# Reordered attention tails, one group's norm and GELU's table on ScalarE, and layer 3 in five units

### What is the reference?

```python
x = L0(x)                                   # a stencil update of x, [16, 128, 128] f32
# L1, and L2 in the same form with its own norm, mask and exact gelu:
x  = x + (softmax(q k^T + bias) v) @ Wo + bo
h  = layernorm(x) * g2 + beta2
x  = x + gelu(h @ W1 + b1) @ W2 + b2        # L1: gelu is z * sigmoid(1.702 z)
# L2 ends with a gate per batch element, x2 being its feed-forward result:
x  = x_in + gate * (x2 - x_in)
# L3:
pooled   = x.mean(axis=1)
base     = sigmoid(relu(pooled @ w1.T + b1) @ w2.T + b2)
strength = base * sigmoid(safety_score)
response = (x @ basis) @ basis.T[:, :R] @ resp_w.T + resp_b + safety_bias
out      = x + strength * response
```

### What was edited?

In both attention tails TensorE turns groups 0 and 1 of the context ahead of the transposes of unit NU-3, projects group 0 ahead of unit NU-2's transposes, and does the last `pv` ahead of group 2's projection; ScalarE takes the copies for the projections ahead of exponentials and PSUM copies, and its last Gram-Schmidt norm comes after the PSUM copy of unit NU-2. ScalarE then loads GELU's table and normalizes group 0, which VectorE did before. The buffer `cT` moves out of the region of the scores.

In the second feed-forward VectorE first forms `V * gate + X` for each group and later makes the new x straight from PSUM with one operation per batch element. Layer 3 runs in five units of 4, 4, 4, 2 and 2 batch elements; the last `down` signals after its second and its fourth element, and the layer-3 work of units 1 to 3 is placed between its elements. Each unit has its own store and semaphore. `evac`, `gate1`, `hidden`, `gate2` and `gate` of layer 3 (the first and the last two not shown in full) take a unit's size in place of 4.

```diff
+UNITS = ((0, 4), (4, 4), (8, 4), (12, 2), (14, 2))
...
-        cT = work(1024, 2, GW)
+        cT = within(bias_flat, 1024, 2, GW)
...
-        yS = work(6144, 2, GB, D)
...
+        def z_of(i):
+            n = UNITS[i][1]
+            at = n * (i // NG)
+            return zS[:, min(i, 3) % 2, at:at + n, :]
...
-            for g in range(NG):
-                sp.wait_ge(r_o, g + 1)
-                if g >= 1:
-                    sp.wait_ge(r_out, 16 * g)
-                sp.dma_start(out[GB * g:GB * g + GB].rearrange("b s d -> s b d"), zS[:, g % 2, :, :]).then_inc(r_out, 16)
-            sp.wait_ge(r_out, 16 * NG)
+            for i, (b, n) in enumerate(UNITS):
+                sp.wait_ge(r_o, i + 1)
+                sp.dma_start(out[b:b + n].rearrange("b s d -> s b d"), z_of(i)).then_inc(r_out[i], 16)
+            for i in range(NUN):
+                sp.wait_ge(r_out[i], 16)
...
             def residual(l, g):
                 grp = slice(GB * g, GB * g + GB)
-                pool.wait_ge(m_n, NG * l + g // 2 * 2 + 2)
+                pool.wait_ge(p_first, 2 + l + 1)
+                pool.wait_ge(m_n, (NG - 1) * l + g // 2 * 2 + 1)
...
-                transposes(NU - 3)
-                pv(NU - 4)
                 pe.wait_ge(a_add, 2 * NU * (l + 1))
                 turn_context(l, 0)
                 turn_context(l, 1)
+                transposes(NU - 3)
+                pv(NU - 4)
                 back(B - 3)
+                out_projection(l, 0)
                 transposes(NU - 2)
-                out_projection(l, 0)
                 pv(NU - 3)
                 out_projection(l, 1)
                 transposes(NU - 1)
                 turn_context(l, 2)
                 pv(NU - 2)
                 back(B - 2)
+                pv(NU - 1)
                 out_projection(l, 2)
-                pv(NU - 1)
                 back(B - 1)
...
                 def turn(g):
                     n = NG * l + g + 1
-                    pe.wait_ge(m_n, n)
+                    pe.wait_ge(*((p_first, 2 + l + 1) if g == 0 else (m_n, n - 1 - l)))
...
                     pe.wait_ge(m_g, NF * n)
-                    if g >= 2:
+                    if l == 0 and g >= 2:
                         pe.wait_ge(m_t, n - 2)
+                    if l and g >= 2:
+                        pe.wait_ge(m_x, g - 1)
                     for j in range(GB):
+                        bank, at = 6 + g % 2, j
+                        if l and g == NG - 1 and j >= 2:
+                            bank, at = 6, j - 2
+                            if j == 2:
+                                pe.wait_ge(m_x, NG - 1)
                         for f in range(NF):
-                            ins = mm(P[:, 6 + g % 2, D * j:D * j + D], gT[g % 2][:, f, D * j:D * j + D], W2[:, l, f, :],
+                            ins = mm(P[:, bank, D * at:D * at + D], gT[g % 2][:, f, D * j:D * j + D], W2[:, l, f, :],
                                      start=(f == 0), stop=(f == NF - 1))
+                        if l and g == NG - 1 and j == 1:
+                            ins.then_inc(m_y, 1)
                         if between and j < GB - 1:
                             between(j)
                     ins.then_inc(m_y, 1)
...
                 def last_between(j):
                     if j == 0:
                         gate2(0)
+                        response(1)
+                        gate1(1)
                     elif j == 1:
-                        gate1(1)
-                        response(1)
-                    else:
                         gate2(1)
                         turn_out(2)
+                    else:
+                        gate1(2)
+                        response(2)
+                        turn_out(3)
+                        gate2(2)
                 if l:
                     gate1(0)
                     response(0)
                     down(NG - 1, last_between)
-                    gate1(2)
-                    response(2)
-                    gate2(2)
-                    turn_out(3)
                     gate1(3)
                     response(3)
+                    turn_out(4)
                     gate2(3)
+                    gate1(4)
+                    response(4)
+                    gate2(4)
                 else:
                     down(NG - 1, lambda j: turn_normed(1, j) if j < 2 else None)
...
+            def turn_out(i):
+                b, n = UNITS[i]
+                pe.wait_ge(m_x, i + 1)
+                pe.wait_ge(*((r_hT, i - 1) if i >= 2 else (m_hT, 2 * NG)))
+                for j in range(n):
+                    ins = tr(P[:, i % 2, D * j:D * j + D], X[:, b + j, :], ident)
...
-            def response(g):
-                par = g % 2
+            def gate1(i):
+                n = UNITS[i][1]
+                pe.wait_ge(r_hT, i + 1)
+                pe.wait_ge(*((r_ba, i - 1) if i >= 2 else (m_g, 2 * NF * NG)))
+                mm(P[0:R, 4 + i % 2, 8:8 + n], W1T[:, :], pl[:, i % 2, 0:n], start=True, stop=True).then_inc(r_g1, 1)
...
+            def response(i):
+                par, n = i % 2, UNITS[i][1]
+                pe.wait_ge(r_hT, i + 1)
                 pe.wait_ge(rm_dve, 5)
-                pe.wait_ge(*((r_t, g - 1) if g >= 2 else (m_g, 2 * NF * NG)))
-                for j in range(GB):
+                pe.wait_ge(*((r_t, i - 1) if i >= 2 else (m_g, 2 * NF * NG)))
+                for j in range(n):
                     ins = mm(P[:, 2 + par, D * j:D * j + D], cT[:, par, D * j:D * j + D], RM[:, :], start=True, stop=True)
...
-                    gs_norm_of(GS * l + b)
+                    if b < B - 1:
+                        gs_norm_of(GS * l + b)
                     evac(2 * b - 2)
+                out_projection(l, 0)
                 exps(NU - 2)
+                out_projection(l, 1)
                 evac(NU - 3)
-                out_projection(l, 0)
-                out_projection(l, 1)
                 exps(NU - 1)
                 evac(NU - 2)
+                gs_norm_of(GS * l + B - 1)
                 evac(NU - 1)
                 out_projection(l, 2)
                 rstd_of(3 + 2 * l, 0)
+                act.preload_act_table_set("gelu_and_others" if l else "gelu_apprx_sigmoid_and_others")
+                act.wait_ge(p_mean, 2 + l)
+                normed_here(cS, V if l else X, 0)
...
+            def evac(i):
+                act.wait_ge(r_T, i + 1)
+                if i >= 2:
+                    act.wait_ge(r_m, i - 1)
+                    act.wait_ge(r_g1, i - 1)
+                for j in range(UNITS[i][1]):
+                    ins = af(cT[:, i % 2, D * j:D * j + D], P[:, i % 2, D * j:D * j + D], ACT.Copy, accum_out=pl[:, i % 2, j:j + 1])
                 ins.then_inc(r_hT, 1)
...
             gate(1)
             evac(2)
             hidden(2)
+            evac(3)
             gate(2)
-            evac(3)
             hidden(3)
+            evac(4)
             gate(3)
+            hidden(4)
+            gate(4)
...
-                mean_of(3 + 2 * l, 0)
+                mean_of(3 + 2 * l, 0, to_act=True)
                 copy_ctx(B - 1)
-                normed(cS, x1, 0, m_n)
                 row_sums(B - 1)
                 context(B - 1)
+                dve.wait_ge(p_mean, 2 + l)
                 normed(cS, x1, 1, m_n)
                 out_projection(l, 2)
...
+                if l:
+                    old_plus_gated(0)
+                    old_plus_gated(1)
+                    new_x(0)
+                    response_matrix(3)
+                    response_matrix(4)
+                    v.tensor_tensor(CB[:, 0, :], CB[:, 0, :], CB[:, 1, :], ALU.add).then_inc(cb_sum, 1)
+                    old_plus_gated(2)
+                    new_x(1)
+                    old_plus_gated(3)
+                    new_x(2)
+                    response_biased(0)
+                    response_out(0)
+                    response_biased(1)
+                    response_out(1)
+                    new_x(3)
+                    response_biased(2)
+                    new_x(4)
+                    response_out(2)
+                    response_biased(3)
+                    response_out(3)
+                    response_biased(4)
+                    response_out(4)
+                    return
...
-                    else:
-                        v.tensor_tensor(yS[:, par, :, :], four(P[:, 6 + par, :]), V[:, grp, :], ALU.add).then_inc(m_t, 1)
-                        dve.wait_ge(m_t, n)
-                        for j in range(GB):
-                            b = GB * g + j
-                            ins = v.scalar_tensor_tensor(X[:, b, :], yS[:, par, j, :], GATE[:, b:b + 1], X[:, b, :], ALU.mult, ALU.add)
-                        ins.then_inc(m_x, 1)
-                        if g == 0:
-                            response_matrix(3)
-                            response_matrix(4)
-                            v.tensor_tensor(CB[:, 0, :], CB[:, 0, :], CB[:, 1, :], ALU.add).then_inc(cb_sum, 1)
```

(161 more changed lines are left out.)

### What did one profiled run look like?

How to read it: one execution, slowest core, us unless ns; L and a number is a source line. 1 busy time by engine, 2 the same in 40 slices (tenths; PEclk the granted TensorE clock), 3 DMA queues, 4 the chain that set the end, 5 groups by cost and what they waited for, 6 DMA issues and landing times.

```text
span 334.4 us, 8948 instructions
## 1 busy us (share of the span) xinstructions
PE 302.8 (91%) x3045; PEld 213.1 (64%) x3045; DVE 233.3 (70%) x1478; ACT 236.7 (71%) x459; POOL 185.7 (56%) x235
## 2 busy tenths in 40 slices
PE   3998898899999998979998878999999988899992
PEld 2786456566767666747785455566676677476782
DVE  6595865877878785783277648888898857843274
ACT  6738748789888898565454497989989994654722
POOL 7860037889898887022000298999988960650000
PEclk9999999999999999999999999999999999999997
DMA  6999339999999800000001200000000000000012
GB/s 180 254 234 228 109 95 224 221 233 210 238 236 201 184 2 3 2 0 2 0 3 35 82 11 1 2 4 2 1 2 3 3 2 1 2 0 2 0 50 77
DMA packets 45020, 26.25 MB, mean 78 GB/s; under 512 B 2352, under 2 KB 43824, under 8 KB 44976
## 3 DMA queue, kind: packets, MB, share of 16 engines
q1 hardware_dynamic: 44688, 25.35, 35.5%
q10 hardware_dynamic: 288, 0.33, 0.4%
HBM read 20.95 MB, written 1.05 MB: 66 GB/s over the span
## 4 chain that ended last, share of the span: by engine, by line
PE 63%; ACT 12%; DVE 10%; POOL 9%; issue 4%; DMA 2%; SPq 0%; DVEq 0%; ACTq 0%
PE P L603 13%; PE P L735 8%; PE P L725 8%; PE P L578 7%; POOL WORK L375 7%; PE P L628 6%; DVE WORK L1290 4%; ACT WORK L988 4%; PE P L591 2%; ACT WORK L981 2%; PE P L504 2%; PE P L689 2%; PE P L574 2%; PE P L466 1%; PE P L613 1%
## 5 line engine op out<-in xcount | busy, mean ns | idle before, releaser
L375 POOL TENSOR_TENSOR WORK<-WORK,MX 128x1024 f32<-128x1024 f32 x64 | 120.2, 1899 | 73.5 <-DVE MX L1290 73.5
L988 ACT ACTIVATE WORK<-P 128x1024 f32<-128x1024 f32 x64 | 65.0, 1016 | 15.8 <-PE P L603 15.8
L603 PEld LDWEIGHTS P<-CST,WORK 128*128 128x128 f32 x512 | 55.5, 141 | 29.5 <-issue 26.0
L603 PE MATMUL P<-CST,WORK 128*128 128x128 f32 x512 | 68.0, 276 | 6.6 <-ACT WORK L981 2.7
L1290 DVE CUSTOM_DVE_ANT_0 WORK<-P,FS 128x128 f32<-128x128 f32 x256 | 56.5, 286 | 17.8 <-PE P L578 17.8
L981 ACT ACTIVATE WORK<-WORK 128x1024 f32<-128x1024 f32 x64 | 67.3, 1051 | 0.8 <-POOL WORK L375 0.8
L1290 DVE CUSTOM_DVE_ANT_0 WORK<-P,CST 128x128 f32<-128x128 f32 x256 | 56.5, 286 | 14.7 <-PE P L578 14.6
L628 PE MATMUL P<-WORK,VP 128*32 128x128 f32 x1024 | 41.2, 279 | 2.7 <-DVE gcm L1273 2.7
L1290 DVE DVE_READ_ACCUMULATOR2_ANT MX<- 128x1 f32 x512 | 42.7, 83 | 0.0
L578 PE MATMUL P<-KM,QF 32*128 32x512 f32 x256 | 36.5, 639 | 1.5 <-DVE MX L1290 1.3
L628 PEld LDWEIGHTS P<-WORK,VP 128*32 128x32 f32 x1024 | 24.1, 109 | 13.4 <-issue 12.9
(11 more groups left out here) (175 smaller groups left out, 525.8 us busy)
## 6 DMA issues: line engine op xcount, KB each, us to landing
FS<-in_fside_Bx16xSxS SPq DMA_DIRECT2D x64, 256.0 KB, 6.8
WORK<-in_x SPq DMA_DIRECT2D x4, 256.0 KB, 3.6
KM<-WORK SPq DMA_DIRECT2D x16, 64.0 KB, 1.9
WF<-in_w_ff SPq DMA_DIRECT2D x2, 512.0 KB, 7.9
KM<-FS SPq DMA_DIRECT2D x16, 64.0 KB, 1.9
out<-WORK SPq DMA_DIRECT2D x4, 256.0 KB, 2.3
WA<-in_w_attn SPq DMA_DIRECT2D x1, 512.0 KB, 5.8
V<-MSK SPq DMA_DIRECT2D x2, 256.0 KB, 6.2
```

The source lines that it names most:

```text
L375: pool.tensor_tensor(SE[:, c, :, :], SE[:, c, :, :], MX[:, c, :, None].to_broadcast([128, HU, S]), ALU.subtract).then_inc(a_sub, 1)
L603: ins = tr(P[:, 4 + hh // 4, S * (hh % 4):S * (hh % 4) + S], SE[:, v % 4, hh, :], ident)
L988: af(pT[:, v % 2, :, :].rearrange("p h k -> p (h k)"), P[:, 4:6, :].rearrange("p a k -> p (a k)"), ACT.Copy).then_inc(a_pT, 1)
```

### How long did it take before?

| | |
|---|---|
| time, median of 3 runs | 338.33 us (336.63 to 338.44) |
| the profiled execution's own time | 336.33 us |
| its span | 334.4 us |
| TensorE busy | 302.8 us, 91% |
| VectorE busy | 233.3 us, 70% |
| ScalarE busy | 236.7 us, 71% |
| GpSimd busy | 185.7 us, 56% |
| chain that ended last | TensorE 63%, ScalarE 12%, VectorE 10%, GpSimd 9%, issue 4%, DMA 2% |

### What did the forecast say?

TensorE runs almost without a gap between the two attention-to-feed-forward passages and the end, so passage savings stay. Two passages at 1.0 plus 0.1 us give 2.2, the end 0.7, sum 2.9: 338.33 becomes 335.4 us, range 334.0 to 337.1.

### Faster or slower?

Faster: a run takes 1.4% less time than it did.

The changed kernel takes 332.75 us (median of 4 runs, 331.89 to 333.80) against 338.38 us before (4 runs, 336.63 to 339.06, timed together with it). The ratio is 0.9861 with a 95% interval of 0.9820 to 0.9902: faster by about 4.7 us.

A forecast was written before the change was run, and what follows sets the result against it.

The forecast's parts named there:

- ScalarE's norm: Group 0's norm in each passage: starts only after the table load and takes about as long as VectorE's 1.11 us.
- the order of the tails: Attention tails before group 0's norm: the new order mainly fills gaps there, worth 0.1 us more per passage.
- the table load: Each passage, before the first GELU: loaded earlier, it leaves the path, saving 1.0 us of its 1.28 us.
- The end: After the last down product: shorter steps save 1.3 and about 2 us, that product ends about 2.3 us later; 0.7 net.
- The way to a slower time: End loses 2.3 us with little back, ScalarE's load and norm delay each passage 0.3 us: about 339.5 us; slower 0.05.

### Why was the prediction wrong?

**Main cause.** The kernel got faster by 4.7 us, not 2.9 us, and the main cause is the new order of the attention tails on TensorE and ScalarE. With only the tails' old order put back, and the early table, ScalarE's norm and the new end all kept, the kernel took 335.67 us, 0.9938 of the kernel before; the changed kernel has 0.9861, so the order is worth about 2.6 us of the 4.7 us. With the new order and the new end, but table and norm as before, it took 331.89 us, a ratio of 0.9831, no slower than with them.

**The step that failed: the order of the tails was priced at 0.1 us of a passage.** A passage is the stretch from attention to feed-forward, counted from the start of unit 27's value products to the second up product. The prediction said that the order mainly fills gaps ahead of group 0's norm. It does, but the gaps were on the path. With the old order put back the first passage took 18.30 us instead of 17.06 us, 1.24 us more. With table and norm as before, the new order took the second passage from 18.69 to 16.96 us, 1.73 us less.

The traces show which operation each chain went through. In the kernel before, ScalarE's copy of the last unit's turned probabilities came 9.07 us into the second passage. Behind it stood the copy of group 2's context, group 2's projection, the last value products, VectorE's copy of those at 12.50 us, the norm, and group 0's turn at 14.01 us. With the new order, and table and norm as before, VectorE's copy came at 10.78 us, 1.72 us earlier, directly behind VectorE's own additions and variance steps. With the norm on ScalarE, its variance steps began at 10.72 us in the old order, where they waited for VectorE's additions and statistics. In the new order they began at 9.48 us, 1.24 us earlier, directly behind ScalarE's copy of group 2's context; the turn moved from 14.19 to 12.94 us.

One part of the order brings nothing by itself as long as ScalarE has the norm: with the last value products put back behind group 2's projection the second passage took 17.10 us against 17.09 us. So it is the earlier turns, projections and copies, with the later Gram-Schmidt norm, that count there; those were not parted from each other. With the norm on VectorE that part wasn't tried. An estimate from the traces is 0.6 us of a passage, since VectorE's copy comes at 11.37 us with the value products behind the projection and at 10.78 us with them ahead of it.

**A second step failed: the table load was priced at 1.0 us of a passage.** The load does leave the path, but it had cost only part of its 1.28 us there. It ran beside the first up product of 1.13 us, whose end the GELU needs anyway, and ended 0.6 us after it. From group 0's turn to the second up product, with the norm on VectorE, the early load saves 4.68 - 4.15 = 0.53 us in the second passage and 4.65 - 4.07 = 0.58 us in the first. The prediction took 1.0 us of its 1.28 us for its cost. For the load itself the Trainium skill, "ScalarE: Activation LUTs", section "What ACT_TABLE_LOAD costs", has about 1283 ns; every load in these traces agrees, with 1283 ns. The same section adds a drain of about 1380 ns to every switch, 2.66 us in all. The traces differ, and they decide: in the kernel before, from the end of the copy ahead of the load (286.76 us) to the start of the GELU behind it (288.07 us) are 1.31 us.

**A third was sized wrongly: ScalarE's norm.** It was said to be about as long as VectorE's 1.11 us. It takes 1.65 us, and it starts only when the load is done, as the prediction had it, so group 0's turn comes at 12.94 us of the passage against 12.28 us with the norm on VectorE: 0.66 us lost. Together, step by step over four kernels, for the second passage:

| order of the tails | table | group 0's norm | passage, us | step |
|---|---|---|---|---|
| old | late | VectorE | 18.69 | |
| new | late | VectorE | 16.96 | -1.73 |
| new | early | VectorE | 16.43 | -0.53 |
| new | early | ScalarE | 17.09 | +0.66 |

The change's sum is -1.60 us where 1.1 us of gain was forecast; the two ScalarE parts together cost 0.13 us of it. What each part is worth depends on the others. In the old order they do gain something (18.71 to 18.30 us in the first passage), since VectorE's norm stood there behind its copy of the last unit's value products, 12.5 us into the passage. And outside the passages the kernels with ScalarE's norm took about 0.3 us less between the first and the second, a term that the prediction did not have.

**The end was about right.** The forecast was a last down product that ends 2.3 us later in exchange for shorter steps behind it, with VectorE's queue setting the end, 0.7 us net. Counted from the second up product, the last product ends at 37.3 us instead of 34.8 us, 2.5 us later, and the steps behind it take 6.6 us instead of 10.1 us, 3.5 us less: 1.0 us net. The chain that ended last runs on VectorE from there on. With the end put back as before, that part took 44.90 us against 43.90 us. What pays is the last group in halves: with layer 3 in four whole units, and the new x still made straight from PSUM, the kernel took 335.68 us, 0.9952 of the kernel before, and the steps behind the last product 10.2 us, 0.9 us of that the price of a low clock. The work put ahead of the last product pushed it back in both forms, and only the halves buy that back. The way to a slower time that the prediction named, this delay with little in return and 0.3 us lost in each passage, is what that kernel shows at the end, though not in the passages. Its 339.5 us doesn't add up: 2.3 and twice 0.3 us on 338.33 us make 341.2 us, so 1.7 us had to come back, which isn't little.

**What stays open.** The profiled executions differ by 4.3 us, of which the two passages and the end make 4.27 us; the ratio says 4.7 us (1.4% of the time, with an interval from 1.0% to 1.8%), and the surplus isn't located. Why the part between the passages is 0.3 us shorter with ScalarE's norm isn't shown. Whether the early table without ScalarE's norm beats the changed kernel isn't settled either: its passages are 0.67 and 0.66 us shorter, but the ratios 0.9824 (0.9779 to 0.9869) and 0.9861 (0.9820 to 0.9902) overlap. In its trace 0.29 us came back between the passages and 0.45 us behind them, with a wait of TensorE of 0.58 us for a copy on VectorE.

### What carries over to other kernels?

Price a reordering by the chain behind it, not by the gaps that it fills: find the last operation of another engine that the next stage waits for, and read how much earlier the new order starts it. A table load on one engine costs only what is left of it once the other wait that ends there is taken off, and moving work to a less busy engine can lengthen the path when it queues behind a serial step there. At the very end of this kernel, a smaller last piece shortened every step of the chain, and it paid for a delay of the last product.

### What did the runs show of the hardware?

In the passages where ScalarE has the norm, TensorE idles 0.7 to 1.4 us directly ahead of group 0's turn. In three of ten such passages in these profiles its clock was low just behind that turn. Here is the stretch from the first up product on in the first passage of two kernels, each with the granted clock as the first of the last three columns, first the one with unit 31's value products moved back:

```profile
143.70:147.70 4.00, 4.00 (x15) 2.86 (x16) 0.90 (x5) 1.90 (x3) 2.06 (x2) 0.58 0.00 0
```

and the changed kernel at the same work:

```profile
144.00:148.00 4.00, 3.80 (x17) 2.42 (x18) 1.70 (x7) 2.05 (x5) 1.45 (x2) 1.00 0.00 0
```

A mean of 0.58 is mostly the lower level, 1.2 GHz, against 2.4 GHz. The first up product took 2.08 us in place of 1.12 us, and the passage 18.43 us in place of 17.06 us: 1.4 us, about what the order gains in a passage. In the six passages with the norm on VectorE the first up product always took 1.12 or 1.13 us. Three in ten against none in six is too little to name a cause: the idle time in the three (0.73, 0.84 and 1.4 us) was no longer than in the other seven.

ScalarE's table load had no pause around it: in the kernel before, the copy ahead of the load starts at 286.17 us and takes 0.59 us, the load starts at 286.77 us and takes 1.28 us, and the GELU starts at 288.07 us. And ScalarE's norm, an Identity with scale and bias per partition, ran behind the load of GELU's table with no further load: the changed kernel has eight table loads, as the kernel before.
